# A state-space block with a parallel feed-forward: the next chunk's layer norm moved from before the scan to right after the tail

### Which function is being tuned?

```python
xn = layernorm(x)                                  # x: (8, 4096, 1024)
# state-space branch, d_inner = 2048, d_state = 16
xc, z = split(xn @ in_proj_w.T)
u  = causal_conv1d(xc, conv_w) + conv_b            # 4 taps, dense 2048 x 2048
dt = clip(sigmoid(u @ dt_w.T + dt_b), 1e-4, 1.0)
A  = -exp(A_log);  Bm = u @ B_w.T;  Cm = u @ C_w.T
# for each step t:
state = exp(clip(dt * A, -5, 5)) * state + dt * Bm * u + 1e-6
y     = sum(state * Cm, axis=-1) + D * u
ssm   = (y * silu(z)) @ out_w.T
# feed-forward branch with weights quantized to -1, 0, 1
ffn   = relu(xn @ Wq1.T + b1) @ Wq2.T + b2
out   = x + ssm + ffn
```

### What does the change do?

The layer norm of chunk c+2 is emitted right after the tail of chunk c, ahead of the front stage of chunk c+1, instead of just before the scan of chunk c+1. The load of x for chunk c+2 is emitted just before it, instead of after the front stage. The layer norm of chunk 1 stays where it was, before the loop.

```diff
         emit_front_b(0, prolog=True)
+        if NCH > 1:
+            emit_ln(1)
 
         for c in range(NCH):
-            if c + 1 < NCH:
-                emit_ln(c + 1)
-                units = build_units(c + 1)
-            else:
-                units = []
+            units = build_units(c + 1) if c + 1 < NCH else []
             sch.mark("tensor", f"sc{c:02d}")
             sl = emit_scan(c, units)
...
             emit_tail(c)
+            if c + 2 < NCH:
+                emit_xload(c + 2, extra=[(sV, fev_last[c])])
+                emit_ln(c + 2)
             if c + 1 < NCH:
                 sch.mark("tensor", f"fb{c + 1:02d}")
                 emit_front_b(c + 1)
...
-            if c + 2 < NCH:
-                emit_xload(c + 2, extra=[(sV, fev_last[c])])
```

### What did one profiled run look like?

The page is one execution under the profiler, slowest core; times in us unless marked ns, Lnnn a source line. Parts: engine busy times, 40 slices in busy tenths (PEclk is TensorE's granted clock), DMA queues, the critical chain, the costliest instruction groups (busy, mean ns, idle before and its releaser), DMA issues.

```text
span 16639.3 us, 292059 instructions; the slowest of 8 cores (16048.2 to 16639.3 us)
## 1 busy us (share of the span) xinstructions
PE 12878.3 (77%) x103496; PEld 10793.6 (65%) x103496; DVE 7783.6 (47%) x16169; ACT 5988.7 (36%) x15192; POOL 4311.6 (26%) x4230
## 2 busy tenths in 40 slices
PE   2321879889797988979798897979797979797953
PEld 2211767767575777757576775768686868686843
DVE  2224036173553617264462726455464646464645
ACT  4631025152342415243241514334252525252534
POOL 0000014041331405132240503223242424141423
PEclk8655778777777877777777777788898989898976
DMA  5644534434343444434344443445454545454531
GB/s 179 240 159 144 159 119 159 135 126 145 114 150 110 159 127 138 145 114 146 113 157 122 145 146 113 144 126 163 127 182 127 182 127 183 126 183 125 183 93 59
DMA packets 612553, 2368.21 MB, mean 142 GB/s; under 512 B 79616, under 2 KB 79616, under 8 KB 597760
## 3 DMA queue, kind: packets, MB, share of 16 engines
q1 hardware_dynamic: 592672, 2206.90, 42.7%
q0 software_dynamic: 18432, 142.61, 2.3%
HBM read 2206.64 MB, written 142.61 MB: 141 GB/s over the span
## 4 chain that ended last, share of the span: by engine, by line
PE 71%; DVE 17%; issue 4%; DMA 4%; ACT 4%; DVEq 0%; SPq 0%; POOL 0%; ACTq 0%; POOLq 0%
PE ps L746 37%; PE ps L1206 9%; PE ps L1083 6%; PE ps L1029 6%; DVE arena L919 5%; PE ps L988 5%; PE ps L1162 5%; DVE arena L866 3%; DMA arena<-W 2%; DVE arena L329 1%; ACT arena L371 1%; PE ps L686 1%; ACT arena L326 1%; PE ps L1241 1%; DMA arena<-in_proj_w 1%
## 5 line engine op out<-in xcount | busy, mean ns | idle before, releaser
L746 PE MATMUL ps<-arena 128*128 128x256 bf16 x49152 | 6189.0, 295 | 217.9 <-DVE arena L701 217.9
L876 POOL TENSOR_TENSOR arena<-arena 128x256 f32<-128x256 f32 x4096 | 4237.4, 1035 | 7490.1 <-DVE arena L866 7490.1
L746 PEld LDWEIGHTS ps<-arena 128*128 128x128 bf16 x49152 | 5166.5, 105 | 1212.0 <-issue 222.3
L919 DVE TENSOR_TENSOR_SCAN arena<-arena 128x256 f32<-128x256 f32 x4096 | 3054.3, 746 | 109.7 <-ACT arena L901 109.7
L854 DVE TENSOR_TENSOR arena<-arena,ps 128x256 f32<-128x256 f32 x4096 | 1723.3, 421 | 1766.7 <-PE ps L833 1374.6
L901 ACT ACTIVATE arena<-arena 128x256 f32<-128x256 f32 x4096 | 2081.4, 508 | 1062.3 <-DVE arena L854 1034.0
L897 ACT ACTIVATE arena<-arena 128x256 f32<-128x256 f32 x4096 | 2020.3, 493 | 3.2
L866 DVE TENSOR_TENSOR arena<-arena,ps 128x256 f32<-128x256 f32 x4096 | 1699.7, 415 | 8.0 <-DVE arena L919 5.4
L906 ACT ACTIVATE arena<-arena 128x1 f32<-128x1 f32 x4080 | 827.6, 203 | 1929.0 <-DVE arena L919 1926.1
L1206 PE MATMUL ps<-arena 128*128 128x256 bf16 x12288 | 1497.2, 291 | 0.3 <-DMA arena<-dtT 0.3
L1206 PEld LDWEIGHTS ps<-arena 128*128 128x128 bf16 x12288 | 1277.8, 104 | 216.9 <-issue 0.5
(11 more groups left out here) (101 smaller groups left out, 6763.9 us busy)
## 6 DMA issues: line engine op xcount, KB each, us to landing
arena<-cvT SPq DMA_DIRECT2D x2048, 512.0 KB, 3.6
arena<-ipT SPq DMA_DIRECT2D x512, 512.0 KB, 3.6
arena<-dtT SPq DMA_DIRECT2D x512, 512.0 KB, 3.6
arena<-owT SPq DMA_DIRECT2D x256, 512.0 KB, 3.6
arena<-f1T SPq DMA_DIRECT2D x256, 512.0 KB, 3.7
arena<-f2T SPq DMA_DIRECT2D x256, 512.0 KB, 3.7
arena<-conv_w SPq DMA_DIRECT2D x16, 4096.0 KB, 15.8
cvT<-arena POOLq DMA_DIRECT2D x16, 4096.0 KB, 14.1
```

Of the source, the lines that this page charges most:

```text
L746: e.matmul(bank(PPB[pslot], 0, Tc), wtile(slot, i8 * 2 + wj), xs, start=st, stop=sp),
L876: yv = op("gpsimd", lambda e, j=j, cc=cc: e.tensor_tensor(out=a(A_Y + cc * Tc, Tc), in0=a(Pbuf(j), Tc), in1=a(A_Y + cc * Tc, Tc), op=Alu.add),
L919: e.tensor_tensor_scan(out=a(SSbuf(j), Tc), data0=a(A_DA + dslot * Tc, Tc), data1=a(Bbuf(j), Tc), initial=a(A_ST + cc * N + n, 1), op0=Alu ...
```

### How long did it take before?

| | |
|---|---|
| time before, median of 3 runs | 16639.46 us (16260.4 to 16946.18) |
| profiled execution, time | 16640.93 us |
| its span on the slowest core (core 4) | 16639.3 us |
| its span on core 0 | 16075.0 us |
| mean granted TensorE clock, core 4 and core 0 | 0.794 and 0.829 |
| busy share of core 4: TensorE, VectorE, ScalarE, GpSimd | 77%, 47%, 36%, 26% |
| TensorE waiting for the layer norm's last line (L602), core 0 | 815.6 us in 16 waits |
| convolution matmuls (L746), share of the chain that ended last, core 4 | 37% |

### What was predicted before the run?

VectorE alone was taken to set the time before the scan, TensorE at z's start. Gain 24 less cost 13 gave 11 us a chunk, times 14 about 155 us; from 16,260 us this came to 16,100, range 15,800 to 16,450.

### Did it help?

The kernel now needs 8.1% less time.

| | before | after |
|---|---|---|
| median of all runs | 16794.57 us (10 runs, 16216.05 to 17239.38) | 16836.84 us (8 runs, 15209.77 to 16976.94) |
| ratio on record, after to before | | 0.9193, interval 0.8971 to 0.9414 |
| lowest span of a core in the profiled execution | 16048.2 us at clock 0.830 | 15231.6 us at clock 0.880 |
| highest span of a core | 16639.3 us at clock 0.794 | 16657.8 us at clock 0.789 |

Nine more runs of the changed kernel are on record beside these eight, from 16437.0 to 17163.11 us.

A forecast was written before the change was run, and what follows sets the result against it.

The forecast's parts named there:

- The gain, 24 us a chunk: Between front part and first scan: of 25.4 us about 1.5 stay, so the scan stage starts 24 us earlier, 14 chunks.
- The cost, 13 us a chunk: At z's start in the front part: waiting for weights about 10 us, square root 1 to 2, slower clock some 2.
- the forecast stop of 10 us: At z's start TensorE stands about 10 us: x load lands in 8.5 us, z's weights an estimated 2 us later.
- the 1 to 2 us for the square root in ScalarE's queue: The layer norm's square root, ahead of z's evacuations, delays them once four PSUM buffers are full: 1 to 2 us more.
- Net 11 us a chunk, 155 us, 1%: Whole kernel: cost 13 and gain 24 leave 11 us net a chunk, times 14 about 155 us, or 1%.
- The time, 16,100 us from 15,800 to 16,450: Whole kernel's forecast time and range, taken from the lowest time before, 16,260 us; within 2% had chance 0.82.
- The way to the other side: Less idle time makes the throttle grant TensorE less; five more throttled chunks give 16,440 us; slower by over 2%: 0.06.
- The price that had been put on such a chunk, 67 us: A throttled chunk's twelve convolution groups cost some 67 us more, from 34.76 us against 29.14 for 264 matmuls.

### Why was the prediction right about the change and wrong about the time?

**The main cause of the 0.9193 is the clock in which the two kernels happened to run, not the change.** With two of each die's four cores given zeros, so that no core is ever granted a clock of 0.81 of full speed, the kernel before took 15382.85 us and the changed kernel 15213.82: 169.0 us, 1.1%. The same comes from real data: the kernel before, run again later, gave 15377.57 and 15379.06 us in the two runs with all cores at a mean clock of 0.877, and the changed kernel 15211.98 and 15209.77 in its two at 0.883, a ratio of 0.989. The first ten runs of the kernel before held no such run, so its lowest were 16216 and 16260 us. By an estimate these are times with some seven chunks in the lower clock: on core 0 a chunk of the kernel before (from VectorE's step at line 1252 of the front part to the next time it comes) took 836 us without a clock of 0.81 and 959 us with it, and 16260 is 15380 and about 7 x 123 us. Two such steps with the lower clock between them, 959.4 us apart:

```profile
12549.21 0.68 DVE L1252 TENSOR_TENSOR arena<-ps,arena 16x512 bf16<-16x512 f32 x1 [163.92 <-ACT arena L1248]
...
13508.62 0.68 DVE L1252 TENSOR_TENSOR arena<-ps,arena 16x512 bf16<-16x512 f32 x1 [163.92 <-ACT arena L1248]
```

That the lower clock fell to the one kernel less than to the other in those runs is chance as far as the runs show: 13 of 34 dies of the changed kernel kept a mean clock of 0.87 or more, and 17 of 54 of the kernel before.

**What sets the clock.** A granted clock of 0.81, between the two levels 0.50 (1.2 GHz) and 1.00 (2.4 GHz), appeared on all four cores of a die in matching patterns that are shifted between the pairs of cores: by 8.9 ms on one die in the profiled run before, by 13.0 and 4.0 ms on the two dies in the one after. It came upon one core in the midst of matmuls without a pause, and vanished on every core of both dies when half of each die's cores multiplied zeros. So real matmuls of two cores did not bring it, and those of four did while they ran at the same time, if the shift of the patterns is that of the cores' starts, as it seems to be. How much of a run it covers then depends on how far apart the pairs start, which no line of the kernel sets. Why the starts differ, the traces don't show. The Trainium skill, "TensorE: Matmul & The Clock Gate", Part 1, "Seeing it yourself", has a rule of this kind: a peak-current limiter takes a die to 13/16 of the clock once three of its cores run dense matmuls, one or two busy cores don't trip it, and all-zero operands don't either. The trace agrees in the level (0.81), in the zeros and in the two cores that don't suffice; no run here had three cores on real data.

**The gain, 24 us a chunk: right.** The step was that the layer norm stands alone between the products and the first scan, 25.4 us of which about 1.5 would stay, and that the scan stage moves forward by the rest. With the load moved alone the kernel took 15538.74 us, with the layer norm moved as well 15213.82, both with half of the cores on zeros: 23.2 us for each of 14 chunks. The scan stage did move forward: in the chunks compared, the convolution's second group of matmuls starts 8271.14 - 8066.26 = 204.9 us after the step at line 1252 before, and 8240.50 - 8058.49 = 182.0 us after it now. The small excess of the forecast is in what would stay: 2.5 us and not 1.5, since the exponential's table was not loaded meanwhile, as had been forecast, but in 1.28 us after the last product. The changed kernel's last full chunk, which has the gain and no further load to pay for, took 810.9 us on core 0; in the kernel before, on a core 0 that was never granted 0.81, it took 836.2.

**The cost, 13 us a chunk: right in kind, 2 us too large.** That z's weights would wait behind the load of x was right: TensorE stood 9.57 us for them in one chunk, 132.0 us in 14, and z's 384 matmuls took 44.43 us after that gap instead of 41.92. With the load moved alone the kernel lost 155.9 us, 11.1 a chunk. That the forecast stop of 10 us came out so close is in part luck: in that chunk the load of x was there 6.5 us after its issue and not 8.5, z's weights 2.2 us behind it, as estimated, but the load was issued only 0.9 us after TensorE's last matmul, which the sum had left out. The term that was mis-sized is the 1 to 2 us for the square root in ScalarE's queue: z's 384 matmuls took 44.48 us with the load moved alone and 44.43 with the square root ahead as well, so it cost nothing. Its time was right (first evacuation forecast about 21 us after the tail's end; 8755.30 in a chunk whose last addition began at 8734.60). The likely reason, which no run tested, is that z's start had moved by the 9.57 us, and the four PSUM buffers took what came until then.

**Net 11 us a chunk, 155 us, 1%: right.** Measured: 23.2 - 11.1 = 12.1 us, 169.0 us in all, with half of the cores on zeros.

**The time, 16,100 us from 15,800 to 16,450: wrong.** The step that failed was to start "from the lowest time before, 16,260 us", as if no part of that run had been at the lower clock. The share of that run in the lower clock, some 880 us, was put at nothing. The profile before spoke against it: core 0, on the better die, had a mean clock of 0.829 and took 959 us for a chunk late in its run against 836 early on. Taking the excess off would have given a base of about 15,380 and a forecast of 15,225, an estimate from these chunk times; measured without the lower clock were 15,378 and 15,211. And the range had to say which clock it was for, since the changed kernel alone spread from 15,210 to 17,163 us.

**The way to the other side, that fewer stops would bring more of the lower clock: not borne out.** The changed kernel has the shorter stops, and with half of the cores on zeros it had no stretch at 0.81; on real data its dies kept the higher clock about as often as before (13 of 34, and 17 of 54). A chunk at 0.81 gained almost what one without it did: on core 4 a chunk took about 959 us before and 948 after, and without the lower clock 836 and 823. The price that had been put on such a chunk, 67 us, was too low: it counted the convolution alone, and the whole chunk took 123 us more.

### What carries over to other kernels?

Before two times are compared, read each core's granted clock and the time of one repeated stage at a known clock; here the stage said 1.3% where the times said 8% or nothing. When the clock depends on the neighbours, giving some cores zeros makes a steady bench for everything that isn't about data. When work is moved forward, look at what its load now stands ahead of in the queue: almost half of this gain was paid to weights that had been prefetched before.

### What was not expected of the hardware?

Cores of one launch started up to 13.0 ms apart, nearly the length of the whole run, in pairs (0 with 1, 2 with 3), by the shift of their clock patterns. A die on which all four cores multiplied was granted at most 0.81 and took 959 us for a chunk instead of 836, up to some 1,930 us over a run (17,308 against 15,375). Zeros in two of its cores lifted that wholly and changed the time by nothing else that shows: 15382.85 us with them, 15377.57 and 15379.06 on real data without the lower clock.
